# The last scatter of a graph kernel adds into the result instead of filling a table

**Profiler page.** The page is one execution under the profiler, slowest core; times in us unless marked ns, Lnnn a source line. Parts: engine busy times, 40 slices in busy tenths (PEclk is TensorE's granted clock), DMA queues, the critical chain, the costliest instruction groups (busy, mean ns, idle before and its releaser), DMA issues. The chain is left out here.

```text
span 10969.3 us, 62472 instructions
## 1 busy us (share of the span) xinstructions
PE 3769.9 (34%) x13545; PEld 1839.7 (17%) x13545; DVE 3493.7 (32%) x7364; ACT 1766.2 (16%) x3655; POOL 5857.4 (53%) x5967
## 2 busy tenths in 40 slices
PE   2443323400787776655992343230050000000000
PEld 1000012300333332222441232230030000000000
DVE  4664535610542232322444455230060101010100
ACT  2654420000332221111221000000030000000000
POOL 2655656476024425455222553666737676767676
PEclk8665557755898887877996666665585555555555
DMA  5000000000110000000001001110040111111101
GB/s 146 11 3 17 12 22 6 4 5 9 52 30 14 14 13 11 11 8 11 11 10 52 6 5 28 11 10 12 16 118 7 17 6 17 6 17 6 5 5 51
DMA packets 233943, 223.98 MB, mean 20 GB/s; under 512 B 139072, under 2 KB 207677, under 8 KB 228799
## 3 DMA queue, kind: packets, MB, share of 16 engines
q0 software_dynamic: 190160, 57.39, 6.0%
q1 hardware_dynamic: 42306, 157.10, 4.6%
q10 hardware_dynamic: 1232, 6.80, 0.2%
HBM read 112.75 MB, written 113.25 MB: 21 GB/s over the span
## 5 line engine op out<-in xcount | busy, mean ns | idle before, releaser
L2413 POOL DMA_INDIRECT prop_rows<-step,prop_idx x1176 | 1180.5, 1004 | 514.0 <-issue 385.6
L895 POOL DMA_INDIRECT msg_rows<-t_h,msg_idx x784 | 745.5, 951 | 631.8 <-issue 237.6
L1169 POOL DMA_INDIRECT t_agg<-write_data,write_idx x784 | 781.8, 997 | 372.3 <-issue 238.5
L1568 PE MATMUL nmlp_mid_ps<-nmlp_hid,w_self 128*128 128x500 f32 x1600 | 748.8, 611 | 127.5 <-DVE nmlp_mid L1679 113.3
L1131 PE MATMUL carry_last_ps<-ident,msgs 128*16 128x128 f32 x4 | 1.5, 382 | 2241.5 <-PEq L85 2241.5
L1820 POOL DMA_INDIRECT t_mlp<-emlp_res_rows,tile_write x392 | 397.5, 1014 | 528.2 <-DVE emlp_res_rows L2001 407.9
L943 PE MATMUL msg_out_ps<-wpad,msg_rows_t 128*128 128x256 f32 x1568 | 541.4, 515 | 374.7 <-ACT msg_rows_t L917 245.2
L695 POOL DMA_INDIRECT sorted_once<-low_a_data,low_a_place x392 | 384.5, 981 | 445.9 <-DVE low_a_place L608 319.9
L1020 POOL DMA_INDIRECT msg_sums<-sums,msg_idx x392 | 381.2, 972 | 329.9 <-ACT msg_idx L1029 139.7
L1482 POOL DMA_INDIRECT edge_rows<-t_h,tile_src x392 | 377.3, 963 | 329.8 <-DVE emlp_stack L1354 212.8
L1482 POOL DMA_INDIRECT edge_rows<-t_h,tile_dst x392 | 380.0, 969 | 312.0 <-DVE emlp_stack L1354 194.7
(11 more groups left out here) (403 smaller groups left out, 8527.0 us busy)
## 6 DMA issues: line engine op xcount, KB each, us to landing
prop_rows<-step,prop_idx POOLq DMA_INDIRECT x1176
t_agg<-zero SPq DMA_DIRECT2D x12, 1400.0 KB
nrel_sums<-t_agg SPq DMA_DIRECT2D x25, 672.0 KB
msg_rows<-t_h,msg_idx POOLq DMA_INDIRECT x784
t_agg<-write_data,write_idx POOLq DMA_INDIRECT x784
emlp_same<-same_flat SPq DMA_DIRECT2D x14, 896.0 KB
step<-msgs SPq DMA_DIRECT2D x3, 3136.0 KB, 8.9
t_mlp<-nmlp_res_rows POOLq DMA_DIRECT2D x25, 265.6 KB
```

What stands on the lines that cost most here:

```text
L895: pool.indirect_dma_start(out=rows[:, g, k * width:(k + 1) * width], out_offset=None, in_=table, in_offset=bass.IndirectOffsetOnAxis(ap=id ...
L1169: pool.indirect_dma_start(out=table, out_offset=bass.IndirectOffsetOnAxis(ap=idx[:, g, k:k + 1], axis=0), in_=data[:, g, k * width:(k + 1) ...
L1568: last = nc.tensor.matmul(mid_ps[:, h, 0:M], w["self"][:, j, h * P:(h + 1) * P], hid[:, u % 2, j, :], start=(j == 0), stop=(j == 1))
L2413: pool.indirect_dma_start(out=rows[:, g, k * width:(k + 1) * width], out_offset=None, in_=table, in_offset=bass.IndirectOffsetOnAxis(ap=id ...
```

**Timings so far.**

| what | value |
|---|---|
| median of the timed runs | 10967.45 us |
| the profiled execution | 10971.14 us, span 10969.3 us |
| GpSimd (POOL) busy | 5857.4 us, 53% of the span |
| VectorE (DVE) busy | 3493.7 us, 32% |
| TensorE (PE) busy | 3769.9 us, 34% |
| DMA, mean over the span | 20 GB/s |
| HBM read, written | 112.75 MB, 113.25 MB |

**Task.**

```python
def _L3_gnn_ref(x, weights, row, col):
    def step(y, _):
        msg = weights[:, None] * y[col]
        y_new = jax.ops.segment_sum(msg, row, num_segments=N_NODES)
        return (y_new, None)
    y, _ = jax.lax.scan(step, x, None, length=LAYER_NUMBER)   # 4
    return y
...
h = jnp.maximum(_layernorm(x, axis=-1), 0.0)
x = x + _L3_gnn_ref(h, edge_weight, src, dst)
return x
```

**Modification.** The last scatter writes into the result `out` with `compute_op=add`. For that `out` must hold the rows of `x` before, and these are stored by SyncE during the first propagation pass, whose block does not end before the store has landed. The table `y4`, its zeroing and `finish_phase` are gone.

```diff
-def write_phase(nc, s, name, o, parts, width, table, beside=None):
+def write_phase(nc, s, name, o, parts, width, table, beside=None, add=False):
+    how = dict(compute_op=ALU.add) if add else {}
...
                             in_=data[:, g, k * width:(k + 1) * width], in_offset=None,
-                            bounds_check=NODES - 1, oob_is_err=False).then_inc(ring.sems[g], 16)
+                            bounds_check=NODES - 1, oob_is_err=False, **how).then_inc(ring.sems[g], 16)
...
-def propagate_phase(nc, s, name, table, gather, weight, o, msgs, next_gather=None):
+def propagate_phase(nc, s, name, table, gather, weight, o, msgs, next_gather=None, nodes_to=None):
...
+        if nodes_to is not None:
+            nodes_out = ph.sem("nodes_out")
+
+            @block.sync
+            def _(sp):
+                node_dma(sp, node_rows(nodes_to), s["x"][0:NODE_PARTS, :], nodes_out)
+                sp.wait_ge(nodes_out, 32)
...
-def finish_phase(nc, s, table, out):
...
-               ("y0", F + 1), ("y4", F))}
+               ("y0", F + 1))}
...
-                 zero_tables=[tables[n] for n in ("agg0", "agg23", "y4")], ...
+                 zero_tables=[tables[n] for n in ("agg0", "agg23")], ...
...
-            propagate_phase(nc, s, "prop0", tables["y0"], by_src["gather"], weight, by_src, msgs, places)
+            propagate_phase(nc, s, "prop0", tables["y0"], by_src["gather"], weight, by_src, msgs, places, out)
...
-            write_phase(nc, s, "write4", by_src, ((msgs, 0, F),), F, tables["y4"])
-        finish_phase(nc, s, tables["y4"], out)
+            write_phase(nc, s, "write4", by_src, ((msgs, 0, F),), F, out, add=True)
```

More of the change, by code:

```diff
@@ L2508, in graph_kernel @@
         s = dict(ring=PoolRing(ctx, nc), ident=sb("ident", [P, P]), ident16=sb("ident16", [P, P], bf16), ones=sb("ones", [P, 1]), iota=sb("iota", [P, 32]), x=sb("x_nodes", [P, NODE_COLS * F]),
-                 zero_tables=[tables[n] for n in ("agg0", "agg23", "y4")], zero_rows=[t[0:1, :] for t in steps + [sums2]])
+                 zero_tables=[tables[n] for n in ("agg0", "agg23")], zero_rows=[t[0:1, :] for t in steps + [sums2]])
         s["place"] = sb("place", [P, NODE_COLS])
```

**Effect.** Slower: a run takes 1.2% more time than it did.

The changed kernel takes 11096.43 us (median of 8 runs, 11084.0 to 11147.0) beside 10965.12 us for the kernel before on the same chip (8 runs, 10954.58 to 10995.15). The ratio is 1.012 with a 95% interval of 1.0104 to 1.0137: 131 us slower, and clearly so. The profiled execution of the changed kernel took 11102.87 us, with a span of 11100.8 us.

A forecast was written before the change was run, and what follows sets the result against it. The prediction took the kernel's end as bound first by GpSimd issuing the last scatter, then by DMA in the closing phase. It summed 10967 - 50 + 3 - 3 + 5 = 10922 us, range 10900 to 11010.

The forecast's parts named there:

- an adding scatter costs next to nothing: Last scatter: GpSimd's instruction stays at 983 ns, an extra read of each row fits; 5 us added for it.
- strongest way to the other side: Last scatter: GpSimd builds more per row, 0.3 us for each of 392 scatters, 118 us more, about 11035 us.
- break-even: Last scatter: extra time for each adding scatter at which the change gains nothing, some 0.13 us.
- The closing phase goes: After the last scatter: the 58 us phase goes, 8 us of landing and block exit stay; gains 50 us.
- The store of the rows hides in the first pass: First pass: the 6.4 MB store needs some 23 us, mostly hidden beside the fetches; 3 us added.
- The zeroing is off the path: SyncE's zeroing, 246.8 to about 268 us, beside a sorting pass paced by VectorE and GpSimd; 3 us gained.

The follow-up runs named there:

- four forms in turn: Changed kernel with last scatters alternating adding on 128 partitions, plain on 128, adding on 64, plain on 64: 11196.55 us, ratio to before 1.0051.

**Why the prediction was wrong.**

**The step that failed.** The prediction held that an adding scatter costs next to nothing, 5 us in all, because the DMA engines were nearly idle (share 0.04) and GpSimd's 983 ns might stay. The scatter took 224 us longer: GpSimd needs 1556 ns for each of 392 adding scatters. This is the main cause of the outcome. With the add alone taken out the instruction took 984 ns and the kernel 10897.72 us, against 10952.14 us for the kernel before; with the add alone put into the kernel before it took 1557 ns and the kernel 11121.76 us. The prediction had named this as its strongest way to the other side, at 0.3 us for each scatter; the true 0.57 us is nearly twice that, and over four times the break-even of 0.13 us. Its range ended at 11010 us and so left out even the 11035 us that it had worked out for this case.

**Why it could have been doubted.** The idle DMA engines were taken as a sign that more work fits. They were not the resource that paced the stage. GpSimd was, with 983 ns busy and 0.30 us of issue for each scatter, no wait for a buffer, and not one row of the profile showed what an adding scatter costs on it. With all rows out of bounds the DMA share fell to 3.8% and the instruction still took 1557 ns, so the share said nothing on the price. The Trainium skill, in "DMA: Bandwidth & Descriptors", section "SWDGE vs HWDGE vs iDMA", says that only GpSimd can issue an accumulating DMA and that its software computes the descriptors. The trace agrees in that the added time stands in GpSimd's own instruction, while the gap ahead of it stays at 0.30 us.

**The closing phase goes.** Forecast 50 us gained, measured 48.8 us from the last scatter's start to the end (58.9 to 10.1 us). The kernel with the add taken out, which keeps this gain beside two small terms, came out 54 us under the kernel before (30 to 72 us). Right, in mechanism and in size.

**The store of the rows hides in the first pass.** Forecast 3 us, measured 1.0 us on that pass (519.2 to 520.2 us), although the DMA engines were at 0.55 for 40 us. Right.

**The zeroing is off the path.** Forecast 3 us gained. With the zeroing put back into the changed kernel the first sorting pass ended 1.0 us later, and the whole kernel showed no loss: it came out 77 to 146 us over the kernel before, the changed kernel 114 to 150. Right that it is nearly free; 3 us are too few for these runs to tell from nothing.

**What stays open.** The parts add up to 175 us (224 - 49), and the kernel lost 131 us (114 to 150 by its interval). The difference stands ahead of the first propagation pass, in stages that the change does not touch: the last scatter starts 43.5 us earlier. The timed runs show the same wherever all 392 scatters add. With the add put into the kernel before, 170 us were lost (131 to 187) of 224; with the zeroing put back, 118 us (77 to 146) of 175; with every row out of bounds, 138 us in a single run, of 175. On one and the same chip the kernel with the zeroing put back took 173 us more than the one with the add taken out (11070.54 against 10897.72 us), although its scatter alone took 224 us more. Where fewer add, no such gain is needed to explain the times: with none adding 30 to 72 us were gained for the 49 us of the closing phase; with half of the scatters adding the parts give +53 us (scatter +101.6, closing -49), and the interval is +28 to +86 us; with one in eight adding the parts give +33 us, and -6 to +45 were measured, which would also allow a part of it.

The removed zeroing is not the cause, since the scatter started even earlier with it put back. GpSimd's own speed is not either, for its fetches in those stages are slower where all scatters add. These are the fetches of the messages with the add taken out, and with the zeroing put back, on the same chip:

```profile
L895 POOL DMA_INDIRECT msg_rows<-t_h,msg_idx x784: 941/947/2851, 1545.2 to 6633.2; - x196
```

```profile
L895 POOL DMA_INDIRECT msg_rows<-t_h,msg_idx x784: 948/955/2417, 1543.3 to 6595.4; - x196
```

In the profile with the add put into the kernel before the last scatter starts 77 us earlier, and 49 of them lie between 2777 and 5889 us of the kernel before, in the stages of the two dense networks; but with the add taken out that stretch was also shorter, by 28 us, and these two ran on another chip than the profile they are compared with. On one chip, too, single profiles differ by more than what is looked for: the last scatter started at 10592.3 us with four forms in turn and at 10502.7 us with one in eight adding. So single profiles do not separate the effect from the variation between executions. Its cause was not found.

**What to carry to other kernels.**

When the engine that paces a stage is the one that issues the DMAs, price a new kind of DMA by that engine's time for one instruction, times their number, and not by the bytes or by how idle the DMA engines are. Making hundreds of small scatters add can cost more than a whole pass that loads, adds and stores the table in large pieces: here 224 us against 49 us for 6.4 MB each way. A fusion that removes a phase at bandwidth is worth one small measurement of the fused operation before it is built in.

**What the runs showed of the hardware that was not expected.**

- An adding indirect DMA of 128 rows of 64 bytes keeps GpSimd busy for 1556 ns against 983 ns for a plain one, in an internal table and in the result alike, with all rows or with none in bounds. In a kernel that issues the forms in turn it is 1577 against 1016 ns on 128 partitions and 1427 against 947 ns on 64, so most of the difference is not per row. Most of it is not per packet either: the adding form's packets in excess of the plain one's fell from 112 to 48 there.
- It leaves 144 DMA packets in the records where a plain one leaves 32, and the rows it adds raise the DMA engines' share from 3.6% to 19.9% at nearly the same bytes (2.59 and 2.63 MB); with every row out of bounds it is 3.8%. In the totals of the profile's page the reading of the old values is not to be seen: with the add put into the kernel before, HBM reads stay at 112.75 MB. The Trainium skill, in "Collectives: The Full Stack", section "The bandwidth ceiling: the fold count and why AG ≠ RS ≠ AR", lays the lower rate of a ReduceScatter to the two source reads that its add needs, and not to the adding. That is about collectives; the time that slowed this kernel is not that of such reads, since 1557 ns stood with every row out of bounds. No run here tells what part of the DMA engines' higher share is reading.
- A plain scatter just behind an adding one takes 1016 ns instead of 984. With one in eight adding, on the same chip, those behind it took 1.02, 1.01 and 1.01 us and the next ones 0.98 again.
- In each of the four kernels where all 392 last scatters add, the plain fetches of the messages, thousands of us earlier, take 952 to 955 ns, against 944 to 947 ns in the four others. Why was not tested.
- The kernel before took 10952 us on one chip of the experiments and 11132 us on the other (10965 us beside the changed kernel). That difference of 1.6% is larger than the effect studied, so times are compared here only with those of the same group.
